# Expert biases copied into PSUM by ScalarE in place of bias products on TensorE

## Chip, cores and metric

One core of one Trainium2 chip runs the whole program in one launch. The metric is the device time of an execution in microseconds (us). The engines named below are PE (TensorE, matrix products; PEld is its weight load), DVE (VectorE), ACT (ScalarE), POOL (GpSimd) and SP (SyncE, which here only issues DMA transfers).

## What is computed

Rows are 4 x 1024 tokens of 128 numbers. A modulated sequence mixer comes first; then each token goes to one of 8 experts. Cut to the part that the change touches:

```python
# x_flat: (4096, 128) tokens; expert e gets at most 1024 of them, tok[e]
h = jnp.einsum('ecd,edh->ech', tok, W1) + b1[:, None, :]       # 128 -> 512
h = _layernorm(h, ln1_g[:, None, :], ln1_b[:, None, :])
h = jax.nn.gelu(h, approximate=False)
out_e = jnp.einsum('ech,ehd->ecd', h, W2) + b2[:, None, :]     # 512 -> 128
...
final = _layernorm(outputs, ln_g, ln_b)                         # per token
x = x + gb * final
```

All numbers are float32, and the biases b1 (8 x 512) and b2 (8 x 128) are not zero.

## The kernel before, in words

**Stages.** Up to about 115 us the program does the mixer; until about 142 us it finds each token's expert, counts places, and builds lists of tokens. The last stage, the expert stage, works through 39 tiles (`MAX_TILES`) of 128 tokens, each of one expert. The stage is a pipeline over tiles in which all engines take part. `RING` is 3: most buffers exist three times, and tile t uses number u = t mod 3. The gathered rows have nine buffers (`XRING`).

**One tile t, in the order of its data.**
- GpSimd issues an indirect gather of the tile's token rows from DRAM (L607), five tiles ahead.
- TensorE transposes them (`rows_in`, L1506, into PSUM bank 4), ScalarE copies the transpose to SBUF (`copy_xt`, L812).
- TensorE multiplies with W1 (`up`, L1516, a 128x512 float32 product in two passes, into PSUM bank u) and adds the bias with a second product (L1520): three bfloat16 parts of b1, a 3 x 512 block `BR1`, against ones.
- VectorE takes mean and variance (L1212, L1234, L1243), GpSimd raises the variance to the power -0.5 (L626, a tiny operation), VectorE writes the normed rows (L1222; semaphore s_nh).
- TensorE transposes them in four pieces into bank 3 (`turn`, L1526), ScalarE applies Gelu with gain and shift per partition in four pieces (`gelu`, L820). The expert's number sits in memory; `act.value_load` (L815) puts it in a register ahead of them.
- TensorE multiplies the four pieces with W2 (`down`, L1535, eight passes, into bank 5 + u) and adds b2 with a product from `BR2` (L1537).
- VectorE takes the statistics of that result (L1215), subtracts and scales it (L1228; semaphore s_fo) and finishes the row (L1239); GpSimd issues the indirect scatter to the output (L616).

**Orders written by hand.** Every engine has its own list, and instructions of a list are issued in order.
- TensorE, `tile_step(t)`: up(t+2), rows_in(t+3), down(t-1), turn(t).
- ScalarE, one turn of its loop: copy_xt(t+3), then gelu(t) with its register load.
- VectorE, `expert_step(t)`: statistics of hidden tile t (waits for s_h), of the result of tile t-3 (waits for s_o), then the normed rows of tile t-1, the first step of the result of tile t-4, means, its last step, and the variances for GpSimd.
- GpSimd, its last loop, step t: the power for step t (waits for the variances), the gather of tile t+5, the scatter of tile t-4. It has no other work in the stage; gathers end with tile 38, so the steps from t = 34 on have none.
- SyncE issues all other transfers of this part in one list; the last of them writes the fourth quarter of the token rows (L469). After that it only waits for the end.

The buffers that the change reuses are `Z` (the gates of the mixer, last read by the transposes that count s_tp2 up to 8) and `St` (chunk states of the mixer).

Of the kernel before, what the change touches and what calls it, by code (L numbers as in the profile page):

```python
# [23 lines left out]
P = 128  # L24
# [6 lines left out]
E, H = 8, 512  # L31
# [54 lines left out]
def adaln_program(nc, x, A_log, B_param, C_param, log_dt, in_w, in_b, out_w, out_b, ln_g, ln_b,  # L86
# [7 lines left out]
    with ctx:  # L94
# [3 lines left out]
        def sem(name):  # L98
            return ctx.enter_context(nc.semaphore(name))
# [75 lines left out]
        part_pb = sb("part_pb", [3 * B, PJ], BF16)  # L175
        below = sb("below", [3 * B, 2])
        rowsel = sb("rowsel", [3 * B, B], BF16)
        gb1 = sb("gb1", [QD, 2, P])
        gb1T = sb("gb1T", [P, 2, E, KC])
        b1n = sb("b1n", [QD, P])  # L180
# [134 lines left out]
        s_gl = sem("final_gates_ready")  # L315
        s_b3 = sem("bias_parts_ready")
        s_br = sem("bias_parts_in_rows")
        s_x0 = [sem(f"first_batch_row_loaded{h}") for h in range(2)]
        s_vx = sem("input_variances_ready")
        s_rx = sem("input_rstds_ready")  # L320
# [81 lines left out]
        def _(sp):  # L402
# [56 lines left out]
            for b in range(B):  # L459
                for h in range(2):  # L460
# [7 lines left out]
                sp.wait_ge(s_pje, 2 * b + 2)  # L468
                sp.dma_start(rows[b * L:(b + 1) * L, 0:D].rearrange("(i p) d -> p i d", p=P),  # L469
                             XF[:, b * IC:(b + 1) * IC, :]).then_inc(s_xf, 16)  # L470

            sp.wait_ge(s_pre, 16 * 2 * B)
            for u in range(RING):
# [161 lines left out]
        def _(act):  # L635
# [172 lines left out]
            def copy_xt(t, u, first):  # L808
# [2 lines left out]
                    act.wait_ge(s_h, t - RING + 1)  # L811
                a.copy(XT[:, u, :], PS[:, 4, 0:P]).then_inc(s_xt, 1)  # L812

            def gelu(t, u, first):
                e = act.value_load(texpi[0:1, bass.ds(t, 1)], min_val=0, max_val=E - 1)  # L815
                act.wait_ge(s_hp, t + 1)
                if not first:
                    act.wait_ge(s_o, t - RING + 1)
                for k in range(KC):
                    a.activation(AT[:, u, k, :], PS[:, 3, P * k:P * k + P], ACT.Gelu,  # L820
                                 bias=gb1T[:, 1, bass.ds(e, 1), k],
                                 scale=gb1T[:, 0, bass.ds(e, 1), k]).then_inc(s_a, 1)
# [2 lines left out]
            act.wait_ge(s_te, 1)  # L825
            for u in range(RING):
                copy_xt(u, u, True)
            for u in range(RING):
                copy_xt(RING + u, u, False)
                gelu(u, u, True)  # L830
            with nc.scalar.Fori(1, MAX_TILES // RING - 1) as i:
                for u in range(RING):
                    copy_xt(RING * i + u + RING, u, False)
                    gelu(RING * i + u, u, False)
            for t in range(MAX_TILES - RING, MAX_TILES):
                gelu(t, t % RING, False)
# [427 lines left out]
        def _(pe):  # L1264
# [247 lines left out]
                return [pe.snap(r, donate=True, min_val=0, max_val=E - 1) for r in regs]  # L1512

            def up(t, u, e, following=None):
                pe.wait_ge(s_xt, t + 1)
                m.matmul(PS[:, u, :], XT[:, u, :], W1s[:, bass.ds(e, 1), :].rearrange("p a h -> p (a h)"),  # L1516
                         start=True, stop=False)
                if following is not None:
                    rows_in(following, following, 1)
                m.matmul(PS[:, u, :], ones3[:], BR1[:, bass.ds(e, 1), :].rearrange("p a h -> p (a h)"),  # L1520
                         start=False, stop=True).then_inc(s_h, 1)

            def turn(t, u):
                pe.wait_ge(s_nh, t + 1)
# [4 lines left out]
            def down(t, u, e, first):  # L1529
                dst = PS[:, 5 + u, 0:D]  # L1530
                if not first:
                    pe.wait_ge(s_fo, t - RING + 1)
                for k in range(KC):
                    pe.wait_ge(s_a, KC * t + k + 1)
                    m.matmul(dst, AT[:, u, k, :], W2s[:, bass.ds(e, 1), k, :].rearrange("p a d -> p (a d)"),  # L1535
                             start=(k == 0), stop=False)
                m.matmul(dst, ones3[:], BR2[:, bass.ds(e, 1), :].rearrange("p a d -> p (a d)"),  # L1537
                         start=False, stop=True).then_inc(s_o, 1)

            def tile_step(t, k, c, e):  # L1540

# [63 lines left out]
```

## Time and profile before

| | |
|---|---|
| Median of 3 runs | 287.15 us (286.02 to 287.5) |
| The profiled execution | 288.67 us, of which the traced span is 286.6 us |
| Busy over the span | PE 254.8 us (89%), DVE 216.1 (75%), POOL 173.8 (61%), ACT 157.8 (55%) |
| Chain of work that ended last, by engine | PE 67%, DVE 8%, POOL 6%, DMA 5%, issue 4% |
| Costliest groups, busy us | L820 ACT 58.6, L626 POOL 30.6, L1535 PE 47.8, L1516 PE 40.7, L607 POOL 41.8, L616 POOL 39.6, L1222 DVE 31.5, L1526 PE 25.5 |

The busy share of an engine is an average over stages with different limits, so it is read by stage. A record's "idle before" tells how long its engine had stood and what ended that; "issue" means that nothing in the profile did. PEq, ACTq and the like are the sequencer of an engine: waits, address arithmetic and register loads, which come in order with the engine's operations but are not counted as busy.

### The profile page before, as it was taken

The numbers are of one execution on the slowest core, as the hardware profiler recorded it, in microseconds if no ns is written. First come the engines' busy times: TensorE is split into PE (matmuls) and PEld (weight loads), VectorE is DVE, ScalarE is ACT, GpSimd is POOL, SyncE is SP. The second block draws the span as 40 slices with busy tenths as digits, with TensorE's granted clock in tenths as the row PEclk, the third lists the DMA queues.
The fourth block names the chain that finished last, engine by engine and source line by source line (L and its number), as shares of the span: only waits on it lengthen the run. The fifth ranks groups of instructions, "written<-read, shape, count | busy, mean of one in ns | idle before, by whom it ended". The sixth has DMA issues, their size and how long they took to land.

```text
span 286.6 us, 6472 instructions
## 1 busy us (share of the span) xinstructions
PE 254.8 (89%) x1755; PEld 166.5 (58%) x1756; DVE 216.1 (75%) x873; ACT 157.8 (55%) x420; POOL 173.8 (61%) x220
## 2 busy tenths in 40 slices
PE   0998899989989999898999999999999999999640
PEld 0555565689967677554446565655566655566530
DVE  7789996988945999898377877767777777778530
ACT  3669757698513687579134554445454445555410
POOL 6669763000750666410576888888888888886560
PEclk9999999999999999999999999999999999999975
DMA  5940189952929699980232223222222222220000
GB/s 149 243 148 1 34 210 281 269 146 54 239 57 350 190 334 310 286 247 2 69 104 78 74 73 85 83 83 72 73 68 76 84 83 78 73 68 27 19 5 0
DMA packets 47313, 35.29 MB, mean 123 GB/s; under 512 B 4582, under 2 KB 42589, under 8 KB 47162
## 3 DMA queue, kind: packets, MB, share of 16 engines
q1 hardware_dynamic: 42312, 24.71, 31.3%
q0 software_dynamic: 3744, 9.77, 11.9%
q10 hardware_dynamic: 1234, 0.53, 0.8%
q8 instruction: 11, 0.18, 0.3%
q14 instruction: 12, 0.10, 0.1%
HBM read 24.34 MB, written 11.08 MB: 124 GB/s over the span
## 4 chain that ended last, share of the span: by engine, by line
PE 67%; DVE 8%; POOL 6%; DMA 5%; issue 4%; SPq 4%; ACT 3%; POOLq 0%; DVEq 0%; ACTq 0%
PE PS L1535 14%; PE PS L1516 12%; PE PS L1526 8%; PE PS L1520 4%; PE PS L1506 3%; PE PS L1270 3%; DMA BIG<-k_pad 3%; PE PS L1415 2%; PE PS L1411 2%; PE PS L1443 2%; DMA X<-in_L_attn_x_dram 2%; POOL rs L535 2%; PE PS L1537 2%; PE PS L1350 2%; PE PS L1320 2%
## 5 line engine op out<-in xcount | busy, mean ns | idle before, releaser
L820 ACT ACTIVATE V<-PS,gb1T 128x128 f32<-128x128 f32 x156 | 58.6, 456 | 59.5 <-PE PS L1526 58.2
L607 POOL DMA_INDIRECT SBk<-rows,idgi x39 | 41.8, 1072 | 22.8 <-DVE idsi L1186 15.2
L1535 PE MATMUL PS<-BIG,V 128*128 x312 | 47.8, 295 | 0.9 <-DVE Wst L1228 0.9
L616 POOL DMA_INDIRECT out_dram<-Wst,idsi x39 | 39.6, 1017 | 11.1 <-DVE Wst L1239 7.4
L1535 PEld LDWEIGHTS PS<-BIG,V 128*128 128x128 f32 x312 | 44.3, 202 | 3.0 <-issue 1.3
L1222 DVE TENSOR_SCALAR V<-PS,mv,rs 128x512 f32<-128x512 f32 x39 | 31.5, 806 | 18.4 <-POOL rs L626 17.8
L1516 PE MATMUL PS<-BIG,V 128*128 x78 | 40.7, 603 | 2.4 <-issue 1.6
L626 POOL TENSOR_TENSOR rs<-ve,half 128x2 f32<-128x2 f32 x42 | 30.6, 728 | 11.0 <-DVE ve L1243 10.1
L1212 DVE BATCH_NORM_STATS2 st<-PS 128x6 f32<-128x512 f32 x39 | 27.1, 694 | 6.5 <-PE PS L1520 6.0
L1526 PE MATMUL PS<-ident,V 128*128 128x128 f32 x156 | 25.5, 286 | 1.7 <-ACT V L820 1.7
L578 POOL TENSOR_TENSOR Hh<-Hh,outb 128x1024 f32<-128x1024 f32 x4 | 9.5, 2415 | 23.7 <-ACT SBk L733 23.7
L1215 DVE BATCH_NORM_STATS2 st<-PS 128x6 f32<-128x128 f32 x39 | 11.5, 296 | 14.3 <-PE PS L1537 14.1
L1520 PEld LDWEIGHTS PS<-BIG,ones 3*128 3x128 bf16 x39 | 3.5, 90 | 29.0 <-issue 29.0
L1526 PEld LDWEIGHTS PS<-ident,V 128*128 128x128 f32 x156 | 16.4, 140 | 4.4 <-ACT V L820 2.0
L585 POOL TENSOR_TENSOR rs<-ve,half 128x4 f32<-128x4 f32 x8 | 8.1, 1017 | 17.6 <-DVE ve L1062 16.5
L1270 PE MATMUL PS<-MOD,ident 128*128 128x512 f32 x40 | 18.1, 594 | 0.0
L535 POOL TENSOR_TENSOR rs<-ve,half 128x4 f32<-128x4 f32 x16 | 16.6, 1038 | 1.3
L812 ACT COPY V<-PS 128x128 f32<-128x128 f32 x39 | 10.6, 273 | 11.2 <-PE PS L1506 10.8
L688 ACT ACTIVATE NR<-Hh,nb,rs 128x128 f32 (+1 forms) x32 | 13.2, 481 | 6.1 <-DVE nb L889 6.1
L1320 PE MATMUL PS<-inwG,NTt 128*128 128x256 f32 x64 | 15.3, 382 | 0.9 <-ACT NTt L694 0.9
L1320 PEld LDWEIGHTS PS<-inwG,NTt 128*128 128x128 f32 x64 | 12.0, 190 | 6.6 <-ACT NTt L694 3.4
L1315 PE MATMUL PS<-row_in,pick 128*128 128x512 f32 x32 | 15.1, 593 | 0.0
(254 smaller groups left out, 517.6 us busy)
## 6 DMA issues: line engine op xcount, KB each, us to landing
BIG<-k_pad SPq DMA_DIRECT2D x32, 256.0 KB, 5.7
BIG<-in_L_ffn_W_dram SPq DMA_DIRECT2D x1, 2048.0 KB, 9.8
rows<-GL SPq DMA_DIRECT2D x4, 512.0 KB, 4.5
rows<-Hh SPq DMA_DIRECT2D x8, 256.0 KB, 4.6
out_dram<-Hh SPq DMA_DIRECT2D x8, 256.0 KB, 4.4
rows<-U SPq DMA_DIRECT2D x4, 512.0 KB, 4.4
X<-in_L_attn_x_dram SPq DMA_DIRECT2D x3, 512.0 KB, 6.4
Wst<-la_rows SPq DMA_DIRECT2D x1, 1024.0 KB, 5.2
```

The lines of the kernel that those rows point to most:

```text
L535: g.tensor_tensor(rs[:, w, h, :], ve[:, w, h, :], half[:, 0:HT], ALU.pow).then_inc(done, 1)
L607: pool.indirect_dma_start(out=XG[:, u, :], out_offset=None, in_=rows, in_offset=bass.IndirectOffsetOnAxis(ap=idgi[:, t:t + 1], axis=0), bo ...
L616: pool.indirect_dma_start(out=out_rows, out_offset=bass.IndirectOffsetOnAxis(ap=idsi[:, t:t + 1], axis=0), in_=FO[:, t % RING, :], in_offs ...
L626: g.tensor_tensor(rs1[:, t % RING, :], ve1[:, t % RING, :], half[:, 0:2], ALU.pow).then_inc(s_rsd1, 1)
L820: a.activation(AT[:, u, k, :], PS[:, 3, P * k:P * k + P], ACT.Gelu, bias=gb1T[:, 1, bass.ds(e, 1), k], scale=gb1T[:, 0, bass.ds(e, 1), k]) ...
L1212: last = v.bn_stats(st1[:, u, 0, :], PS[:, u, :])
L1222: v.tensor_scalar(NH[:, w, :], PS[:, w, :], mv1[:, w, 0, 0:1], rs1[:, w, 0:1], ALU.subtract, ALU.mult).then_inc(s_nh, 1)
L1270: m.matmul(PS[:, bank, :], ident[:], rows, start=True, stop=True)
L1320: last = m.matmul(dst, NTt[:, HT * h + i, :], inwG[:], start=False, stop=True, skip_group_check=True)
L1516: m.matmul(PS[:, u, :], XT[:, u, :], W1s[:, bass.ds(e, 1), :].rearrange("p a h -> p (a h)"), start=True, stop=False)
L1526: last = m.transpose(PS[:, 3, P * k:P * k + P], NH[:, u, P * k:P * k + P], ident[:])
L1535: m.matmul(dst, AT[:, u, k, :], W2s[:, bass.ds(e, 1), k, :].rearrange("p a d -> p (a d)"), start=(k == 0), stop=False)
```

## The change

ScalarE copies the two biases of a tile's expert, already spread over the 128 partitions, into the PSUM bank; the products with W1 and W2 then accumulate onto that (start=False), and the two bias products of the tile are left out.

- SyncE loads b1 and b2 once, spread over all partitions, into the space of `Z` and `St`: 2 MB and 0.5 MB, at the end of its list (semaphore s_bs, which ScalarE waits for ahead of copy_xt(3)).
- `seed_hidden(t+3)` stands between copy_xt(t+3) and gelu(t): a register load, a wait until the normed rows of tile t are written (they read the same bank), and a 128x512 copy from SBUF into PSUM.
- In gelu(t), behind its own register load, comes a wait for s_fo and a 128x128 copy into bank 5 + u. The first three tiles have neither seed and keep their bias products.
- up(t) waits for s_sh in addition to s_xt; down(t) waits for s_so in place of s_fo.

```diff
--- before.py
+++ after.py
@@ -175,6 +175,8 @@
         part_pb = sb("part_pb", [3 * B, PJ], BF16)
         below = sb("below", [3 * B, 2])
         rowsel = sb("rowsel", [3 * B, B], BF16)
+        B1R = Z[:].rearrange("p i b d -> p (i b d)").rearrange("p (e h) -> p e h", e=E)
+        B2R = St[:].rearrange("p i g b -> p (i g b)").rearrange("p (e d) -> p e d", e=E)
         gb1 = sb("gb1", [QD, 2, P])
         gb1T = sb("gb1T", [P, 2, E, KC])
         b1n = sb("b1n", [QD, P])
@@ -315,6 +317,9 @@
         s_gl = sem("final_gates_ready")
         s_b3 = sem("bias_parts_ready")
         s_br = sem("bias_parts_in_rows")
+        s_bs = sem("bias_rows_broadcast")
+        s_sh = sem("hidden_bank_seeded")
+        s_so = sem("out_bank_seeded")
         s_x0 = [sem(f"first_batch_row_loaded{h}") for h in range(2)]
         s_vx = sem("input_variances_ready")
         s_rx = sem("input_rstds_ready")
@@ -469,6 +474,12 @@
                 sp.dma_start(rows[b * L:(b + 1) * L, 0:D].rearrange("(i p) d -> p i d", p=P),
                              XF[:, b * IC:(b + 1) * IC, :]).then_inc(s_xf, 16)
 
+            sp.wait_ge(s_tp2, 2 * B)
+            sp.dma_start(B1R.rearrange("p e h -> p (e h)"),
+                         bass.AP(tensor=b1.tensor, offset=0, ap=[[0, P], [1, E * H]])).then_inc(s_bs, 16)
+            sp.dma_start(B2R.rearrange("p e d -> p (e d)"),
+                         bass.AP(tensor=b2.tensor, offset=0, ap=[[0, P], [1, E * D]])).then_inc(s_bs, 16)
+
             sp.wait_ge(s_pre, 16 * 2 * B)
             for u in range(RING):
                 sp.wait_ge(s_sc[u], 16 * (MAX_TILES // RING))
@@ -811,8 +822,17 @@
                     act.wait_ge(s_h, t - RING + 1)
                 a.copy(XT[:, u, :], PS[:, 4, 0:P]).then_inc(s_xt, 1)
 
+            def seed_hidden(t, u):
+
+                e = act.value_load(texpi[0:1, bass.ds(t, 1)], min_val=0, max_val=E - 1)
+                act.wait_ge(s_nh, t - RING + 1)
+                a.copy(PS[:, u, :], B1R[:, bass.ds(e, 1), :].rearrange("p a h -> p (a h)")).then_inc(s_sh, 1)
+
             def gelu(t, u, first):
                 e = act.value_load(texpi[0:1, bass.ds(t, 1)], min_val=0, max_val=E - 1)
+                if not first:
+                    act.wait_ge(s_fo, t - RING + 1)
+                    a.copy(PS[:, 5 + u, 0:D], B2R[:, bass.ds(e, 1), :].rearrange("p a d -> p (a d)")).then_inc(s_so, 1)
                 act.wait_ge(s_hp, t + 1)
                 if not first:
                     act.wait_ge(s_o, t - RING + 1)
@@ -825,12 +845,15 @@
             act.wait_ge(s_te, 1)
             for u in range(RING):
                 copy_xt(u, u, True)
+            act.wait_ge(s_bs, 32)
             for u in range(RING):
                 copy_xt(RING + u, u, False)
+                seed_hidden(RING + u, u)
                 gelu(u, u, True)
             with nc.scalar.Fori(1, MAX_TILES // RING - 1) as i:
                 for u in range(RING):
                     copy_xt(RING * i + u + RING, u, False)
+                    seed_hidden(RING * i + u + RING, u)
                     gelu(RING * i + u, u, False)
             for t in range(MAX_TILES - RING, MAX_TILES):
                 gelu(t, t % RING, False)
@@ -1512,13 +1535,18 @@
                 return [pe.snap(r, donate=True, min_val=0, max_val=E - 1) for r in regs]
 
             def up(t, u, e, following=None):
+                seeded = not isinstance(t, int) or t >= RING
                 pe.wait_ge(s_xt, t + 1)
-                m.matmul(PS[:, u, :], XT[:, u, :], W1s[:, bass.ds(e, 1), :].rearrange("p a h -> p (a h)"),
-                         start=True, stop=False)
+                if seeded:
+                    pe.wait_ge(s_sh, t - RING + 1)
+                last = m.matmul(PS[:, u, :], XT[:, u, :], W1s[:, bass.ds(e, 1), :].rearrange("p a h -> p (a h)"),
+                                start=not seeded, stop=seeded, skip_group_check=True)
                 if following is not None:
                     rows_in(following, following, 1)
-                m.matmul(PS[:, u, :], ones3[:], BR1[:, bass.ds(e, 1), :].rearrange("p a h -> p (a h)"),
-                         start=False, stop=True).then_inc(s_h, 1)
+                if not seeded:
+                    last = m.matmul(PS[:, u, :], ones3[:], BR1[:, bass.ds(e, 1), :].rearrange("p a h -> p (a h)"),
+                                    start=False, stop=True, skip_group_check=True)
+                last.then_inc(s_h, 1)
 
             def turn(t, u):
                 pe.wait_ge(s_nh, t + 1)
@@ -1529,13 +1557,15 @@
             def down(t, u, e, first):
                 dst = PS[:, 5 + u, 0:D]
                 if not first:
-                    pe.wait_ge(s_fo, t - RING + 1)
+                    pe.wait_ge(s_so, t - RING + 1)
                 for k in range(KC):
                     pe.wait_ge(s_a, KC * t + k + 1)
-                    m.matmul(dst, AT[:, u, k, :], W2s[:, bass.ds(e, 1), k, :].rearrange("p a d -> p (a d)"),
-                             start=(k == 0), stop=False)
-                m.matmul(dst, ones3[:], BR2[:, bass.ds(e, 1), :].rearrange("p a d -> p (a d)"),
-                         start=False, stop=True).then_inc(s_o, 1)
+                    last = m.matmul(dst, AT[:, u, k, :], W2s[:, bass.ds(e, 1), k, :].rearrange("p a d -> p (a d)"),
+                                    start=(first and k == 0), stop=(not first and k == KC - 1), skip_group_check=True)
+                if first:
+                    last = m.matmul(dst, ones3[:], BR2[:, bass.ds(e, 1), :].rearrange("p a d -> p (a d)"),
+                                    start=False, stop=True, skip_group_check=True)
+                last.then_inc(s_o, 1)
 
             def tile_step(t, k, c, e):
 
```

## Rows read from the trace of the kernel before

**Rows 1.** Chain of waits around one tile: start us, us, what.

```profile
163.89 0.86 PE PS L1516 x2
164.75 0.32 PE PS L1520
165.07 0.26 PE PS L1506
165.33 0.89 PE PS L1535 x8
166.22 0.16 PE PS L1537
166.38 0.58 PE PS L1526 x4
```

**Rows 2.** Timeline of GpSimd: start us, us, engine, line, operation, [idle before <-releaser].

```profile
138.17 1.29 POOL L607 DMA_INDIRECT SBk<-rows,idgi  x1 [15.20 <-DVE idsi L1186]
...
155.93 0.72 POOL L626 TENSOR_TENSOR rs<-ve,half 128x2 f32<-128x2 f32 x1 [1.52 <-DVE ve L1243]
```

**Rows 3.** GpSimd's groups, 155.9 to 256.1: count | busy us, mean ns | idle us, releasers.

```profile
L607 POOL DMA_INDIRECT SBk<-rows,idgi x30 | 32.2, 1074 | 5.6 <-issue 5.6
L616 POOL DMA_INDIRECT out_dram<-Wst,idsi x30 | 30.4, 1012 | 9.2 <-DVE Wst L1239 7.4 <-issue 1.8
L626 POOL TENSOR_TENSOR rs<-ve,half 128x2 f32<-128x2 f32 x30 | 21.9, 732 | 2.3 <-DVE ve L1243 1.5
```

**Rows 4.** Stretches: us, busy of PE PEld DVE ACT POOL (count), clock, DMA.

```profile
155.90:256.10 100.20, 98.73 (x525) 61.38 (x525) 75.39 (x272) 50.58 (x153) 84.55 (x90) 1.00 0.26 76
...
266.00:270.00 4.00, 2.31 (x15) 1.64 (x13) 2.76 (x12) 2.13 (x6) 1.74 (x3) 1.00 0.05 16
...
272.00:275.20 3.20, 3.20 (x16) 2.74 (x15) 1.07 (x6) 1.25 (x4) 1.40 (x2) 0.54 0.04 12
```

**Rows 5.** Two lines of ScalarE, whole span: ns min/median/max, first and last start.

```profile
L765 ACT COPY U<-PS x8: 592/592/605, 100.0 to 124.7; 128x512 f32<-128x512 f32 x8
...
L815 ACTq TENSOR_LOAD <-texpi x39: 273/279/492, 147.7 to 269.8; - x39
```

**Rows 6.** Timeline of ScalarE in one tile of the stage.

```profile
161.02 1.50 ACT L820 ACTIVATE V<-PS,gb1T 128x128 f32<-128x128 f32 x4 [1.45 <-PE PS L1526]
162.41 0.28 ACT L812 COPY V<-PS 128x128 f32<-128x128 f32 x1
```

**Rows 7.** ScalarE's queue in that tile: ns min/median/max, first and last start.

```profile
L815 ACTq SEQ_ASSERT  x1: 18/18/18, 162.9 to 162.9; - x1
...
L818 ACTq ALU_OP  x1: 35/35/35, 160.8 to 160.8; - x1
```

**Rows 8.** Timeline of ScalarE and TensorE, first and last tiles of the stage.

```profile
147.68 0.27 ACT L812 COPY V<-PS 128x128 f32<-128x128 f32 x1 [1.87 <-PE PS L1506]
...
148.64 1.50 ACT L820 ACTIVATE V<-PS,gb1T 128x128 f32<-128x128 f32 x4 [0.69 <-PE PS L1526]
...
154.75 1.50 ACT L820 ACTIVATE V<-PS,gb1T 128x128 f32<-128x128 f32 x4 [1.41 <-PE PS L1526]
...
259.84 1.50 ACT L820 ACTIVATE V<-PS,gb1T 128x128 f32<-128x128 f32 x4 [1.46 <-PE PS L1526]
...
270.92 0.66 PE L1526 MATMUL PS<-ident,V 128*128 128x128 f32 x4 [1.73 <-ACT V L820]
```

**Rows 9.** Costliest groups of the page: VectorE's NH.

```profile
L1222 DVE TENSOR_SCALAR V<-PS,mv,rs 128x512 f32<-128x512 f32 x39 | 31.5, 806 | 18.4 <-POOL rs L626 17.8
```

**Rows 10.** Chain of waits near the end of the program.

```profile
271.58 1.65 PE PS L1535 x8
273.22 0.23 PE PS L1537
```

**Rows 11.** Timeline of SyncE's queue: its last transfer.

```profile
125.32 0.36 SPq L469 DMA_DIRECT2D rows<-U  x1
```

**Rows 12.** DMA issues: engine, operation, count, KB each, median us to landing.

```profile
Wst<-la_rows SPq DMA_DIRECT2D x1, 1024.0 KB, 5.2
```

## Prediction

> **What bounds the kernel now.** I name tile t's steps so: up(t) (L1516, bias L1520), rows_in (L1506), NH(t) (VectorE, L1222), turn(t) (L1526), gelu(t) (L820), down(t) (L1535, bias L1537), o(t) its result, pow(t) (GpSimd, L626). I read first the chain of waits. It runs over TensorE for nearly the whole expert stage, and a tile of it shows up 0.86, bias 0.32, rows_in 0.26 and down 0.89, then 0.16 for the second bias and 0.59 for turn [rows 1]: 3.1 us. That looks like a TensorE bound from which the change takes 0.32 + 0.16 = 0.48 us a tile.
>
> I then asked who else is full. GpSimd starts pow(4) at 155.93 after 1.52 us of waiting [rows 2], and from there to 256.1 it does 30 of each of its three things [rows 3]: 100.2 / 30 = 3.34 us a step. Its groups add up to 21.9 (pow) + 32.2 (gather issues) + 30.4 (scatter issues) = 84.5 us busy; the idle time beside them is 5.6 + 9.2 + 2.3 us, of which one wait for VectorE is 1.5 us [rows 3]. What is called a wait of L616 for VectorE (7.4 us in 24 times) is 0.31 us each, the same as where "issue" is named (1.8 us, the other 6), and the code orders that scatter behind a step that had already ended: it is GpSimd's own gap. So GpSimd issues pow, gather, scatter and the next pow with no free moment: it sets 3.34 us a tile. TensorE needs 3.1 and is busy for 98.7 of 100.2 us [rows 4], because it is paced and its waits lie inside down. The chain follows an engine that is nearly full, not the one that sets the pace. The change touches no GpSimd instruction, so from 155.9 to 256.1 its best possible gain is nothing. What is left are the steps ahead of 155.9 and those behind 256.1, and what the change adds.
>
> **TensorE, removed.** 36 of 39 bias products of each kind go: 0.32 and 0.16 us each [rows 1], 17 us in all. About 31 pairs of them lie in the GpSimd-paced stretch and give nothing. Only those of the last steps can count.
>
> **ScalarE, added.** Per tile a 128x512 and a 128x128 copy into PSUM and a second register load. The 128x512 copy from PSUM to SBUF takes 592 ns at L765; the 128x128 one 0.28 us [rows 5, 6]. From SBUF into PSUM no row shows it; bounds 0.5 and 0.7, I take 0.59, since length sets it. ScalarE is busy for only 50.6 of 100.2 us [rows 4], so by shares it has room. But its instructions issue in order and the register loads stand between them. From the first gelu of a tile to copy_xt (L812) is 162.41 - 161.02 = 1.39 us [rows 6]. The load behind copy_xt takes 0.28 [rows 5] and its check starts 0.5 us behind that copy's start [rows 6, 7]; the wait's register step and the address take another 0.2 to 0.25 (L818 at 160.8, gelu at 161.02 [rows 6, 7]). So the hidden seed starts 0.75 to 0.85 us behind copy_xt, I take 0.80. The second load starts only once that seed is issued: the out seed is 0.80 behind it, longer than the copy itself (0.59). The first gelu is 0.25 behind. A ScalarE round becomes 1.39 + 0.80 + 0.80 + 0.25 = **3.24 us**, against GpSimd's 3.34. Bounds: 2.5 if loads run ahead of the copies (then only the copies count: 1.39 + 0.5 + 0.25 + 0.25), and 3.65 if both loads take the longest seen, 0.49 [rows 5]. Nearest is the steady load of 0.28. The new queue order also delays TensorE: up(t+3) now waits for its seed. In the round the seed ends 1.07 - 0.59 = 0.48 us ahead of gelu(t), up starts at about gelu(t) - 0.4 and needs 1.12 us unpipelined, down(t) ends 2.0 us behind gelu(t)'s start and turn(t+1) 2.6, under 3.24: TensorE then has slack and ScalarE is the second ring.
>
> The Trainium skill speaks against this in "DMA: Bandwidth & Descriptors", section "Latency and other measured facts": a tensor_load has a floor of about 600 ns. By that the round would be an estimated 3.9 us and the change would cost some 20 us. The trace has 279 ns as the median of 39 loads [rows 5]; the measurement decides, and no number here uses the page's.
>
> **Head.** The first seed waits for copy_xt(3) at 147.68 [rows 8]: it starts at 148.45 to 148.5 and ends 149.1, and up(3), which now follows turn(0) at once, waits for that. gelu(0), at 148.64 now, comes behind its second load at 149.3, 0.7 later. Its successors follow every 3.0 us (no out seeds yet), so gelu(2) starts at 155.5 in place of 154.75 [rows 8]. down(1) ends 0.45 later, since TensorE has caught up by the bias products; pow(4) moves from 155.93 to about 156.4. Bounds: 0 if the first loads cost nothing, 1.0 if their longer first time (0.49) recurs.
>
> **Middle.** GpSimd goes on at 3.34 a step: pow(34) at about 256.6. ScalarE starts 0.76 late but runs at 3.24: gelu(34) would be at 155.5 + 32 x 3.24 = 259.2. It can't be ahead of NH(34): pow 0.73, NH 0.81 [rows 9] and a gap, 1.6 in all, seed 0.2 to start, then 0.8 and 0.25 more make pow(34) + 2.84 = 259.4. Now it is at 259.84 [rows 8].
>
> **Tail.** Behind the last gather GpSimd needs 0.73 + 1.01 and gaps, about 2 us a step [rows 3], and sets nothing. gelu(35) follows by 3.24. From there no seed stands in front: gelu(36) and gelu(37) follow by 1.50 + 0.3 (last part of down) + 0.59 + 0.25 = 2.64 each, and turn(38) 1.55 behind gelu(37): 10.1 us behind gelu(34), so 269.5 against 270.92 [rows 8], 1.4 us earlier. down(37)'s bias product is on the chain of waits there (0.23 [rows 10]): 1.65. With a round of 3.26 the same sum gives 1.25. I take **1.4 us** earlier at the end of the program.
>
> **Broadcasts.** SyncE issues its last transfer now at 125.32 [rows 11]; 2.5 MB follow it. At the rate of the like broadcast, 1 MB in 5.2 us [rows 12], they need 13 us, until 139 to 142; the first seed needs them at 147.7. Who is queued behind them: nothing on SyncE's queue; the first gather, on GpSimd's, is issued at 138.17 [rows 2] and may share their end: bounds 0 and 1.5 us (half of the 3 us of overlap), I take 0, since they are nearly through by then.
>
> **Sum.** Against the profiled execution (288.67 = span 286.60 + 2.07): -1.4, so 287.3. That execution lies 1.5 us above the median of the runs; I put the change on the median: 287.15 - 1.4 = **285.7 us**.
>
> **The rivals.**
> *ScalarE's round becomes the bound (slower).* It has 0.10 us of room in 3.34, and every 0.01 of its round moves gelu(34) by 0.32. End against now: -1.4 at 3.25, +0.2 at 3.30, +1.5 at 3.34; from there GpSimd waits too, and at 3.40 it is +3.4: 290.5 us. For it: 1.6 us of the round are two register loads with their checks that no row shows in this order. Against it: each part was taken as it stands in the trace.
> *The clock helps.* Over 272 to 275.2 the granted clock is 0.54, nearly all at 1.2 GHz, after TensorE had been busy for 2.31 of 4.00 us over 266 to 270 [rows 4]; down(37) takes 1.65 us there, against 0.89 at 2.4 GHz [rows 1, 10]. If it and part of down(38) come ahead of the fall, another 0.8 to 1 us goes: -2.4, 284.7 us.
> *The clock hurts.* TensorE's busy share in the middle falls from 98% to 2.6 / 3.34 = 78%, in pieces. At 1.2 GHz its 2.6 us would be 1.65 / 0.89 = 1.85 times that, 4.8: over 3.34, +44 us, 331 us. Against it: 58% busy over 266 to 270 kept 2.4 GHz [rows 4]. The Trainium skill, "TensorE: Matmul & The Clock Gate", section "A second HAM failure mode: psum-queue depth-cycling", tells of such a kernel whose short idle gaps between groups made the clock swing.
> *The chain is right and TensorE the bound.* Then 0.48 x 35 = 17 us go: 270 us. Against it GpSimd's full 100 us [rows 3].
> *Broadcasts delay the first gathers:* +1.5 on top, about 287.2 us.
>
> **How the numbers follow.** Round of 3.29 or less (forecast): 0.52, giving -1.7 to -0.1. Round of 3.29 to 3.34: 0.15, up to +1.5. Above it: 0.15. Clock helps 0.10, clock hurts 0.03, chain right 0.02, broadcasts 0.03. About 0.5% (1.44 us) is what a measurement of this kernel can tell from no change. Faster by more: 0.30 of the forecast's 0.52, the helping clock and the chain: 0.42. Slower: 0.15 + 0.03 and 0.02 for a head worse than counted: 0.20. Rest 0.38. The range goes from 284.3 (clock helps, round at its floor) to 290.0 (round of 3.38).
>
> **What would show it.** Right: GpSimd's steps stay at 3.34 from about 156.4 to 256.6 with no wait; L1516 idles for its seed; ScalarE's first gelus are 3.2 to 3.3 apart until gelu(34) at 259.4 to 260; seeds start 0.8 behind the instruction ahead of them; TensorE's busy share is near 78% at a granted clock of 1.00. Wrong: GpSimd waiting for L1243 in the middle (ScalarE's round is the bound), GpSimd's steps under 3.3, or a clock below 1.00 before 265.

## The result and the profile after

The changed kernel takes 285.68 us (median of 20 runs) against 286.97 us (20 runs of the kernel before): a ratio of 0.9957, 95% interval 0.9942 to 0.9972, so 1.2 us faster, 0.8 to 1.7. One of the 20 executions took 1246.28 us; nothing here tells why, and the ratio and the interval leave it out. The profiled execution took 285.54 us, its span 283.7 us.

The page of the kernel after: the span, the engines' shares of the chain of work that ended last, and the costliest groups of up (L1542) and of the hidden seed (L829) as line, engine, operation, count | busy us, mean ns | idle us before, with what ended it.

```profile
span 283.7 us, 6601 instructions
...
PE 29%; POOL 27%; DVE 16%; issue 12%; DMA 5%; SPq 4%; ACT 3%; DVEq 0%; POOLq 0%; ACTq 0%
...
L1542 PE MATMUL PS<-BIG,V 128*128 x78 | 43.5, 640 | 12.1 <-ACT PS L829 8.3
...
L829 ACT COPY PS<-Z 128x512 f32 x36 | 21.3, 591 | 17.5 <-DVE V L1245 15.0
```

Before, 67% of the chain lay on TensorE; now it is spread: TensorE 29%, GpSimd 27%, VectorE 16%. The hidden seed itself takes 591 ns, as the copy in the other direction does (592 ns [rows 5]), and ScalarE idles 17.5 us ahead of the seeds, 15.0 of it for VectorE's NH (L1245).

GpSimd's groups over the thirty steps from pow(4) to pow(34), then where the first gather and pow(4) stand in its timeline (start us, us; idle before in brackets). They answer to [rows 3] and [rows 2].

```profile
L618 POOL DMA_INDIRECT SBk<-rows,idgi x30 | 32.2, 1074 | 5.6 <-issue 5.6
L627 POOL DMA_INDIRECT out_dram<-Wst,idsi x30 | 30.4, 1012 | 9.2 <-DVE Wst L1262 7.7 <-issue 1.5
L637 POOL TENSOR_TENSOR rs<-ve,half 128x2 f32<-128x2 f32 x30 | 21.9, 732 | 2.3 <-DVE ve L1266 1.5
```

```profile
137.62 1.29 POOL L618 DMA_INDIRECT SBk<-rows,idgi  x1 [15.20 <-DVE idsi L1209]
...
156.14 0.72 POOL L637 TENSOR_TENSOR rs<-ve,half 128x2 f32<-128x2 f32 x1 [1.48 <-DVE ve L1266]
```

Busy, counts and gaps are those of before to 0.1 us, with 0.3 us behind each gather and ahead of each scatter. The thirty steps took 100.15 us; before, 100.19.

The stretches of after: us, busy time of PE, PEld, DVE, ACT and POOL (count), granted clock, DMA. They answer to [rows 4].

```profile
156.10:256.30 100.20, 88.32 (x463) 59.42 (x463) 73.24 (x272) 76.92 (x217) 84.55 (x91) 1.00 0.26 76
...
266.00:270.00 4.00, 2.27 (x19) 1.98 (x18) 1.78 (x7) 2.23 (x8) 2.46 (x3) 1.00 0.10 35
270.00:272.00 2.00, 1.94 (x13) 1.48 (x12) 1.09 (x7) 1.32 (x4) 1.29 (x2) 1.00 0.06 19
```

TensorE's busy time in the middle fell from 98.7 to 88.3 us with no gain in pace and at a granted clock of 1.00; ScalarE's rose from 50.6 to 76.9.

Last, the waits of that stretch (who waits <- for whom: total us, count, mean us).

```profile
ACT PS L829 <- DVE V L1245: 14.4, 24, 0.8
...
PE PS L1542 <- ACT PS L829: 6.7, 23, 0.8
```

In 23 tiles up now waits for its seed, and in 24 the seed waits for NH, which waits for GpSimd's pow. The new waits form a ring that GpSimd drives.

The trace splits at GpSimd: everything up to its first gather (the front), from there to pow(4) (head), thirty steps (middle), from pow(34) to the last scatter (tail).

| us | front | head | middle | tail | profiled execution |
|---|---|---|---|---|---|
| before | 138.17 | 17.76 | 100.19 | 22.81 | 288.67 |
| after | 137.62 | 18.52 | 100.15 | 19.75 | 285.54 |

So the head lost 0.8 us, the middle is unchanged, and the tail gained 3.1. The front's 0.55 is no effect of the change: over the thirteen traces told of here it lies anywhere from 137.4 to 140.1. The gain in the tail is what had to be explained: 1.4 was expected.

### The profile page after: what moved, and what is told of

The parts are those of the page before. It is cut to its first block, busy times and chain, and to the rows that moved or that the text cites. A ratio compares the mean times of both kernels' runs of the same rounds, so it can differ in the third digit from the quotient of the medians.

```text
span 283.7 us, 6601 instructions
## 1 busy us (share of the span) xinstructions
PE 239.1 (84%) x1683; PEld 162.4 (57%) x1684; DVE 214.0 (75%) x873; ACT 187.7 (66%) x492; POOL 173.8 (61%) x220
## 4 chain that ended last, share of the span: by engine, by line
PE 29%; POOL 27%; DVE 16%; issue 12%; DMA 5%; SPq 4%; ACT 3%; DVEq 0%; POOLq 0%; ACTq 0%
POOL out_dram L627 11%; POOL rs L637 9%; PE PS L1293 3%; DVE Wst L1262 3%; DVE Wst L1251 3%; PE PS L1438 3%; PE PS L1434 2%; DMA BIG<-k_pad 2%; PE PS L1466 2%; PE PS L1542 2%; DMA X<-in_L_attn_x_dram 2%; POOL SBk L618 2%; POOL rs L546 2%; PE PS L1373 2%; PE PS L1343 2%
## 5 line engine op out<-in xcount | busy, mean ns | idle before, releaser
L1542 PE MATMUL PS<-BIG,V 128*128 x78 | 43.5, 640 | 12.1 <-ACT PS L829 8.3
L1245 DVE TENSOR_SCALAR V<-PS,mv,rs 128x512 f32<-128x512 f32 x39 | 31.5, 807 | 26.1 <-POOL rs L637 26.0
L1563 PEld LDWEIGHTS PS<-BIG,V 128*128 128x128 f32 x312 | 42.2, 190 | 14.4 <-issue 12.2
L1563 PE MATMUL PS<-BIG,V 128*128 x312 | 48.1, 294 | 0.9 <-ACT V L840 0.9
L829 ACT COPY PS<-Z 128x512 f32 x36 | 21.3, 591 | 17.5 <-DVE V L1245 15.0
L1554 PE MATMUL PS<-ident,V 128*128 128x128 f32 x156 | 24.8, 281 | 4.5 <-ACT V L840 1.7
L1542 PEld LDWEIGHTS PS<-BIG,V 128*128 128x128 f32 x78 | 11.6, 188 | 20.7 <-issue 20.5
L1554 PEld LDWEIGHTS PS<-ident,V 128*128 128x128 f32 x156 | 17.0, 141 | 8.7 <-DVE V L1245 6.5
```

The lines of the kernel that those rows point to most:

```text
L1245: v.tensor_scalar(NH[:, w, :], PS[:, w, :], mv1[:, w, 0, 0:1], rs1[:, w, 0:1], ALU.subtract, ALU.mult).then_inc(s_nh, 1)
L1542: last = m.matmul(PS[:, u, :], XT[:, u, :], W1s[:, bass.ds(e, 1), :].rearrange("p a h -> p (a h)"), start=not seeded, stop=seeded, skip_gr ...
L1554: last = m.transpose(PS[:, 3, P * k:P * k + P], NH[:, u, P * k:P * k + P], ident[:])
L1563: last = m.matmul(dst, AT[:, u, k, :], W2s[:, bass.ds(e, 1), k, :].rearrange("p a d -> p (a d)"), start=(first and k == 0), stop=(not firs ...
```

## The experiments

The first four ran beside eleven runs of the kernel before on one chip (median 288.09), the second four beside 35 (288.18), the last three beside 23 (286.89). Ratios are against these.

**No bias products at all.** L1516 and the last part of L1535 close their banks, L1520 and L1537 are gone, and there is no seed.

```
-                         start=True, stop=False)
-                m.matmul(PS[:, u, :], ones3[:], BR1[...], start=False, stop=True).then_inc(s_h, 1)
+                         start=True, stop=True)      # L1516; then_inc(s_h, 1) on it
...
-                m.matmul(dst, ones3[:], BR2[...], start=False, stop=True).then_inc(s_o, 1)
```

> The kernel before with all 78 bias products left out and nothing in their place (the expert biases are not added). My theory (GpSimd paces the middle at 3.34 us a step): the steps of L626 stay 3.34 us apart from about 156 to 256, and only the tiles ahead of and behind that gain: 1.5 to 2.5 us less than before, so the change's whole gain and a little more, since no seed delays the first tiles. Rival (TensorE is the bound, as the chain of waits has it): 0.48 us x 39 = 17 to 19 us less, steps of 2.7 us.

Measured: 284.55 us, ratio 0.9895 (0.9856 to 0.9934). Front 137.37, head 16.81, middle 100.19, tail 20.75 us. The first gather and pow(4) in its timeline of GpSimd:

```profile
137.37 1.29 POOL L607 DMA_INDIRECT SBk<-rows,idgi  x1 [15.18 <-DVE idsi L1186]
...
154.18 0.72 POOL L626 TENSOR_TENSOR rs<-ve,half 128x2 f32<-128x2 f32 x1 [1.18 <-DVE ve L1243]
```

This is the most that taking bias products off TensorE can bring: nothing in the middle, and 3.0 us in all by the ratio (1.9 to 4.1; 3.5 by the medians), not the 17 us that the chain of waits promised. It is more than the 1.5 to 2.5 expected: the head is 0.95 us shorter, so bias products do cost something there, which I had not counted. The granted clock fell in this tail too, to 0.50 over 268 to 270 us: the last two down steps took 3.17 us together, against 2.46 in the changed kernel's trace. So its 20.75 us compare with tails of before in which the clock fell, and having less work on TensorE didn't keep the clock up.

**One more copy on ScalarE per tile.** In seed_hidden, ahead of the seed, a 128x512 copy to a spare tile.

```
                 act.wait_ge(s_nh, t - RING + 1)
+                a.copy(junk[:, 0], B1R[:, bass.ds(e, 1), :]...)
                 a.copy(PS[:, u, :], B1R[:, bass.ds(e, 1), :]...).then_inc(s_sh, 1)
```

> The changed kernel with one more 128x512 copy a tile on ScalarE, ahead of each hidden seed, into an unused buffer: some 0.5 us more on ScalarE's round. If that round is the 3.24 us of the prediction, it becomes 3.74, over GpSimd's 3.34: +12 to +14 us against the changed kernel. If the round is what the changed kernel's trace suggests (1.39 + 0.25 + 0.79 + 0.30 = 2.75 us), it becomes 3.25 and stays just hidden: within 1 us of the changed kernel, with L637 still 3.34 apart.

Measured: 294.32 us, ratio 1.0225 (1.0186 to 1.0265). Head 20.42, middle 101.78, tail 24.33. ScalarE's timeline of a tile (start us, us; L831 is the extra copy):

```profile
205.28 1.49 ACT L843 ACTIVATE V<-PS,gb1T 128x128 f32<-128x128 f32 x4
206.66 0.27 ACT L824 COPY V<-PS 128x128 f32<-128x128 f32 x1
207.38 0.62 ACT L831 COPY junk<-Z 128x512 f32 x1 [0.46 <-issue]
207.91 0.58 ACT L832 COPY PS<-Z 128x512 f32 x1
208.43 0.26 ACT L838 COPY PS<-St 128x128 f32 x1
208.63 1.49 ACT L843 ACTIVATE V<-PS,gb1T 128x128 f32<-128x128 f32 x4
```

From gelu to gelu 3.35 us (the mean of the middle is 101.78 / 30 = 3.39). ScalarE was made the bound and the middle lengthened by only 1.6 us: the changed kernel's own round must lie well under 3.34. Neither theory's number came. The extra copy puts its 0.53 us into the round, and junk, the first copy behind copy_xt, starts 0.72 us behind it, where the seed of the kernel without scatters (below) starts 0.44 behind; that is more than I allowed.

**The kernel before and the changed one, each without scatters.** The scatter of a finished tile is left out of GpSimd's step, so the expert rows aren't written; the waits on it go too.

```
-                if t > RING:
-                    scatter(t - RING - 1)
...
-                    if rounds is not None:
-                        dve.wait_ge(s_sc[w], 16 * rounds)
```

> The kernel before without the 39 scatters (expert rows are computed but not written). GpSimd's step falls from 3.34 to about 2.0 us. My theory: TensorE then paces at its 3.1 us: 30 x 0.24 = 7 us less in the middle, and 2 to 4 us at the end where the last scatters go, 9 to 11 in all. Rival (TensorE was the bound already): the middle stays as it is, 2 to 4 us less in all.

> The changed kernel without the 39 scatters. With ScalarE's round at 2.75 and TensorE at 2.6 a tile the steps come down to 2.75 to 2.9 us: some 10 us less than the kernel before without scatters, which is what the change is worth where GpSimd does not pace. If ScalarE's round is 3.24, the steps stay near 3.24 and the two kernels without scatters end within 3 us of each other, the changed one later.

Measured: before without scatters 280.37 us (0.975, 0.9718 to 0.9782), after without scatters 270.65 us (0.9413, 0.9381 to 0.9444). The first is 7.2 us less by the ratio, under the 9 to 11 expected; the difference between the two is the 10 us expected. The middle of each (columns as above), before first:

```profile
157.20:252.50 95.30, 93.83 (x512) 57.96 (x512) 74.11 (x271) 50.11 (x151) 53.64 (x61) 1.00 0.22 62
```

```profile
157.35:245.80 88.45, 82.21 (x453) 57.50 (x453) 73.17 (x271) 75.20 (x211) 53.70 (x61) 1.00 0.23 66
```

With GpSimd at 53.6 us busy, the kernel before goes at 95.27 / 30 = 3.18 us a tile (3.1 expected) with TensorE busy for 93.8 of 95.3, and the changed one at 88.44 / 30 = 2.95 (2.75 to 2.9 expected). The same edit is worth 9.7 us here and 1.2 with the scatters in. This is the plainest evidence for the reading of [rows 3]: the saving is real, and GpSimd covers it.

A tile of ScalarE in the changed kernel without scatters:

```profile
206.45 1.51 ACT L838 ACTIVATE V<-PS,gb1T 128x128 f32<-128x128 f32 x4
207.83 0.28 ACT L821 COPY V<-PS 128x128 f32<-128x128 f32 x1
208.27 0.59 ACT L827 COPY PS<-Z 128x512 f32 x1 [0.16 <-issue]
209.00 0.27 ACT L833 COPY PS<-St 128x128 f32 x1
209.22 1.51 ACT L838 ACTIVATE V<-PS,gb1T 128x128 f32<-128x128 f32 x4
```

Here ScalarE waits for almost nothing, and its round is 209.22 - 206.45 = 2.77 us. That is one of the short ones: the rounds in the middle of this trace run from 2.75 to 3.05 us, with one of 3.6 to 3.9 in every nine, and the mean is the 2.95 above.

**Hidden seeds only from tile 6 on.** The first three seeds, in tiles 3 to 5, are left to bias products; the wait for the broadcasts moves behind them.

```
             for u in range(RING):
                 copy_xt(RING + u, u, False)
-                seed_hidden(RING + u, u)
                 gelu(u, u, True)
...
-                seeded = not isinstance(t, int) or t >= RING
+                seeded = not isinstance(t, int) or t >= 2 * RING
```

> The changed kernel with hidden seeds only from tile 6 on; tiles 3 to 5 keep their bias product for the hidden bank as tiles 0 to 2 do, and ScalarE waits for the broadcasts later. In the changed kernel's trace GpSimd reaches its unbroken row of steps 0.76 us later, counted from its first gather, than in the kernel before. If that delay comes from the first seeds and is carried by GpSimd to the end, this kernel is 0.6 to 0.9 us faster than the changed one (2.0 us faster than before). Rival (the delay is another's, or made up behind): no difference from the changed kernel.

Measured: 286.31 us, ratio 0.9937 (0.991 to 0.9965). Head 17.78 us, that of before: the first three seeds are the whole loss of the head. The trace shows that; in the times the gain over the changed kernel is less sure: the medians differ by 0.7 us (286.31 against 287.02), but the twelve executions of this kernel spread from 284.79 to 288.19, and the intervals of the two ratios overlap.

**The changed kernel again,** as the partner of the last on this chip.

> The changed kernel itself, beside the others of this group: 1.0 to 1.5 us less than before.

Measured: 287.02 us, ratio 0.9966 (0.9939 to 0.9993). Head 18.53, middle 100.17, tail 19.76, which repeats the first trace to 0.02 us. Its front was 140.13. Part of that shows in its windows, where the granted clock was below 1.00 over 60 to 80 us, as otherwise only in the trace with late seeds (front 139.58):

```profile
60.00:80.00 20.00, 17.66 (x419) 17.06 (x414) 16.73 (x47) 15.01 (x40) 4.37 (x2) 0.91 0.48 123
```

**A filling product behind turn(36) and turn(37)**, in the kernel before and in the one with late seeds. It writes bank 4, which nobody needs any more, and keeps TensorE busier ahead of the last tiles.

```
                 if not final:
                     turn(t, u)
+                if static and t >= MAX_TILES - 3 and not final:
+                    fill(4, MOD[:, 0].rearrange("p b d -> p (b d)"), 1)
```

> The kernel before with one unused 128x512 float32 product (0.86 us) behind turn(36) and one behind turn(37), into a bank that is free, where TensorE stands idle for 0.88 and 1.73 us. If TensorE's clock often falls ahead of the last two down steps and costs up to 0.75 us each, holding it gives 0.7 to 1.5 us less than before, and the granted clock is 1.00 until the last product. Rival (the clock at the end costs nothing that counts, or falls all the same): 0 to +0.4 us.

> Late seeds and the two unused products together. If both theories hold: 2 us less than before from the first and 0 to 0.7 us from the second (its clock held longer already in the changed kernel's trace), so 2.0 to 2.7 us less. If the clock does not matter: as the kernel with late seeds.

Measured: 287.75 us (0.999, 0.9966 to 1.0013) and 286.14 us (0.9941, 0.9911 to 0.997). In both profiled executions the clock held to the last products, and the tails were 20.93 and 19.74 us. The times hardly moved: the filled kernel before is 0.3 us under the plain one by the ratio (from 1.0 less to 0.4 more), not the 0.7 to 1.5 expected, and late seeds with fills can't be told from late seeds alone. That the fills gain time isn't shown. They don't hold the tail up either: gelu(36) and gelu(37) start 9.13 and 12.18 us behind pow(34) with them, and 9.13 and 12.17 in the unfilled trace below.

**The kernel before, once more.**

> The kernel before once more, one profile, for the spread of its end. From gather 0 to L626's step 4, 17.76 us again, and 100.2 us to step 34, since both are set by fixed work. The end behind step 34, 22.81 us in the first trace, holds 1.5 us of a TensorE clock at 1.2 GHz over the last two down steps: if that fall is an accident of the execution, this time may show 20.9 to 21.5 us at a clock of 1.00; if it belongs to the kernel, 22.8 again.

Measured: 288.35 us; front 138.30, head 17.78, middle 100.28, tail 22.26. Its stretches (granted clock third from the right), and TensorE and ScalarE around a tile of its tail:

```profile
266.00:270.00 4.00, 2.16 (x13) 1.63 (x13) 2.36 (x13) 2.46 (x7) 1.74 (x2) 0.98 0.10 33
270.00:272.00 2.00, 1.91 (x9) 1.91 (x10) 0.00 (x0) 0.66 (x3) 1.75 (x2) 0.50 0.01 4
```

```profile
259.92 1.10 PE L1535 MATMUL PS<-BIG,V 128*128 x8
...
260.95 0.22 PE L1537 MATMUL PS<-BIG,ones 3*128 x1
...
261.11 0.66 PE L1526 MATMUL PS<-ident,V 128*128 128x128 f32 x4
...
261.93 1.51 ACT L820 ACTIVATE V<-PS,gb1T 128x128 f32<-128x128 f32 x4 [1.38 <-PE PS L1526]
```

The clock fell in the second trace of before too, at 269.8 us (1.2 GHz), after TensorE was busy for 2.16 of 4.00 us; the changed kernel held 2.4 GHz over the same 270 to 272 after 2.27 of 4.00.

**The out seed alone, and the late hidden seed alone.** Each keeps the other bias product.

```
-                seed_hidden(RING + u, u)                        # out seed alone
-                    seed_hidden(RING * i + u + RING, u)
-                seeded = not isinstance(t, int) or t >= RING
+                seeded = False
...
-                if not first:                                   # late hidden seed alone
-                    act.wait_ge(s_fo, t - RING + 1)
-                    a.copy(PS[:, 5 + u, 0:D], B2R[...]...).then_inc(s_so, 1)
```

> The changed kernel with only the out seeds (128x128): the bias product of the hidden bank stays, and there is no hidden seed and no second register load. If the hidden seed in the queue of the first tiles is what costs 0.77 us at the head, the head is 17.8 us again. Its out seed saves TensorE 0.16 us a tile, which only the last three or four tiles can turn into time: 0.3 to 0.9 us less than before in all. If the out seed were the costly part, it would be slower than the changed kernel.

> Hidden seeds from tile 6 on, the bias product of the result kept for all tiles, so one copy and one more register load a tile. It saves TensorE 0.32 us a tile. If the gain at the end comes from TensorE's part between two gelus (up, bias), this keeps most of the late kernel's gain: 1.2 to 1.8 us less than before; if it comes from the result's bias product (in the chain of the last tiles three times, 0.16 each), 0.5 us or less.

Measured: out seed alone 285.92 us (0.9959, 0.9934 to 0.9985), head 17.82, tail 19.95; late hidden seed alone 286.34 us (0.9983, 0.9962 to 1.0004), head 17.77, tail 20.54. The clock held in both traces, so they compare with the filled kernel before (20.93): -0.98 for the out seed, -0.39 for the hidden one. The expectation had it the other way round. A tile of the tail with the out seed alone:

```profile
260.32 1.09 PE L1561 MATMUL PS<-BIG,V 128*128 x8
...
261.25 0.60 PE L1552 MATMUL PS<-ident,V 128*128 128x128 f32 x4
...
262.02 1.50 ACT L840 ACTIVATE V<-PS,gb1T 128x128 f32<-128x128 f32 x4 [0.44 <-PE PS L1552]
```

Without the bias product turn starts 261.25 - 260.32 = 0.93 us behind down, and gelu 0.77 behind turn; with it (the fence above) 1.19 and 0.82. A product that the chain of waits lists at 0.16 us [rows 1], and this tile's timeline at 0.22, costs 0.31 from down to gelu where it stands between down and turn. Over gelu(34) to gelu(37) the out seed alone gains 0.83 us, in steps of some 0.3, 0.2 and 0.3. So most of the tail's gain is the out seed's (0.98 of 1.18 us), and it leaves the head as it was; the hidden seed costs 0.76 us in the head and adds 0.2 in the tail. By these parts the small copy alone (-0.9) is worth more than both copies (-0.4), and its medians agree (-0.97). Its ratio against before (0.9959) and that of the changed kernel (0.9957, 0.9966) don't tell the two apart.

## Why the prediction was right, and where it wasn't

**The bound: right.** GpSimd's step stayed at 3.34 us, with the products and without them (100.15 against 100.19, and 100.19 with no bias product at all), and only taking work from GpSimd let the edit show (9.7 us). The rival that the chain of waits is right, 17 us, is refuted by the run without bias products.

**ScalarE's round: right in its verdict, its size wrong.** I forecast 1.39 + 0.80 + 0.80 + 0.25 = 3.24 us. (Two small slips in that passage: the lower bound given as 2.5 adds up to 2.39, and the 1.07 in TensorE's slack is 0.80 + 0.25 = 1.05.) At full speed the tile without scatters shows 1.38 + 0.44 + 0.73 + 0.22 = 2.77, and 2.95 is the mean. The out seed and the last step were about right; the term that failed is the start of the hidden seed behind copy_xt, 0.44 in place of 0.80. The queue shows part of it. The register load that belongs to the seed, and then ScalarE's timeline of that tile in the changed kernel:

```profile
L827 ACTq TENSOR_LOAD <-texpi x1: 276/276/276, 207.3 to 207.3; - x1
```

```profile
206.15 1.50 ACT L840 ACTIVATE V<-PS,gb1T 128x128 f32<-128x128 f32 x4
207.53 0.27 ACT L823 COPY V<-PS 128x128 f32<-128x128 f32 x1
207.98 0.59 ACT L829 COPY PS<-Z 128x512 f32 x1 [0.17 <-DVE V L1245]
208.76 0.27 ACT L835 COPY PS<-St 128x128 f32 x1 [0.19 <-issue]
208.98 1.50 ACT L840 ACTIVATE V<-PS,gb1T 128x128 f32<-128x128 f32 x4
```

The load starts at 207.3, 0.2 us *before* copy_xt (207.53): the queue seems to hand copy_xt on while the last part of gelu is running and to go ahead to the load. I had read the same time in [rows 6, 7] (a check 0.5 us behind the copy's start) as a time that a seed must always wait. In the tile with the extra copy the hidden seed's load starts at 206.7, level with copy_xt (206.66) as in [rows 6, 7], and the first copy behind it comes 0.72 later; the out seed's load there starts at 207.5, 0.4 us ahead of the hidden seed (207.91), and the out seed follows that by 0.52. What decides whether a load gets ahead of the copy in front of it isn't shown. So the rival of the slower side, ScalarE as the bound, had about 0.4 us of room (3.34 against the mean of 2.95) and not 0.10; its chance of 0.15 was too high. In the middle, the seed waits for NH instead (14.4 us in 24 tiles), which costs nothing.

The Trainium skill ("DMA: Bandwidth & Descriptors", section "Latency and other measured facts") gives a tensor_load a floor of about 600 ns. The trace doesn't agree: 276 ns here, 279 in [rows 5].

**Head: the sign right, the size wrong.** Expected +0.45, measured +0.76 and again +0.75. The changed kernel's timeline of its first tiles:

```profile
147.18 0.27 ACT L823 COPY V<-PS 128x128 f32<-128x128 f32 x1 [1.92 <-PE PS L1529]
...
148.06 0.59 ACT L829 COPY PS<-Z 128x512 f32 x1 [0.61 <-issue]
...
148.89 1.12 PE L1542 MATMUL PS<-BIG,V 128*128 x2 [1.36 <-ACT PS L829]
...
151.93 1.50 ACT L840 ACTIVATE V<-PS,gb1T 128x128 f32<-128x128 f32 x4 [0.53 <-PE PS L1554]
...
153.99 0.23 PE L1566 MATMUL PS<-BIG,ones 3*128 x1
...
154.97 1.50 ACT L840 ACTIVATE V<-PS,gb1T 128x128 f32<-128x128 f32 x4 [0.82 <-PE PS L1554]
```

The seed starts 0.88 us behind copy_xt(3) (0.80 expected) and up(3) waits 1.36 us for it. gelu(2) starts at 154.97, which is 17.35 us behind the first gather against 16.58 in [rows 8, 2]: 0.77 later, as forecast (0.75). What failed is the next clause, that TensorE has caught up by the bias products: o(1), the bias product at 153.99 here, is still one of tiles 0 to 2, and its gelu is late already. So the 0.3 taken off again never came, and pow(4) is late by all of gelu's delay. Late seeds give the 0.75 back in the trace; the medians differ by 0.7 us, within their spread.

**Tail: the mechanism right, the sum too small for the trace, too large for the seeds.** The starts in after:

```profile
256.29 0.73 POOL L637 TENSOR_TENSOR rs<-ve,half 128x2 f32<-128x2 f32 x1
...
259.00 1.50 ACT L840 ACTIVATE V<-PS,gb1T 128x128 f32<-128x128 f32 x4
...
261.75 1.50 ACT L840 ACTIVATE V<-PS,gb1T 128x128 f32<-128x128 f32 x4
...
264.70 1.50 ACT L840 ACTIVATE V<-PS,gb1T 128x128 f32<-128x128 f32 x4 [1.28 <-PE PS L1554]
...
267.43 1.50 ACT L840 ACTIVATE V<-PS,gb1T 128x128 f32<-128x128 f32 x4 [1.06 <-PE PS L1554]
...
276.04 0.98 POOL L627 DMA_INDIRECT out_dram<-Wst,idsi  x1 [0.30 <-issue]
```

gelu(34) starts at 259.00 (259.4 to 260 forecast), 2.71 us behind pow(34), at the floor that NH sets (2.84 forecast), and gelu(35), (36) and (37) follow by 2.75, 2.95 and 2.73. I had 3.24, 2.64 and 2.64: the sum behind gelu(34) comes out the same (8.43 against 8.52) because two terms were wrong in opposite directions. Without the seeds but with the clock held, the filled kernel before has 3.04, 3.56 and 3.05. Held against held, the tail is 20.93 -> 19.75: 1.2 us gained. Against the profiled execution it is 3.1, and the other 1.9 are not the seeds' work: some 0.8 of it is the clock (next), and 1.1 a late phase of that trace, in which gelu(34) to gelu(37) came 1.1 to 1.2 us later behind pow(34) than in both other traces of before (3.72 against 2.53 for gelu(34)); why isn't shown. I had laid the sum on that one execution.

**The clock helps (0.10): in the two traces it came; its share of the gain is not shown.** Two of two plain traces of before lost the clock ahead of the last products, and neither trace of the changed kernel did. But the plain trace with late seeds lost it, and so did the one with no bias products at all. down(37) in the chain of waits of after:

```profile
268.99 0.65 PE PS L1554 x4
269.65 0.91 PE PS L1563 x8
```

It takes 0.91 us in place of 1.65 [rows 10]. The price of the fall, with the trace that fell less the one that held, is 22.26 - 20.93 = 1.3 us in the kernel before and 21.07 - 19.74 = 1.3 with late seeds (which fell in its plain trace and held with the filling product). How often it happens can only be guessed from the mean granted clock that each execution lists: it is either 0.980 or less, or 0.982 or more. A low mean tells that the clock fell in some busy stretch, not in which (the second trace of after, at 0.977, lost it at 60 to 80 us and held it at the end).

| kernel (chips together) | executions with mean clock up to 0.980 | their median | median of the others |
|---|---|---|---|
| before | 36 of 69 | 288.28 | 286.81 |
| after | 4 of 31 | 287.16 | 286.22 |
| before, filled | 4 of 12 | 288.13 | 287.16 |
| late seeds | 5 of 12 | 287.37 | 285.67 |

The rows mix chips, 19 of the 31 executions of after come from the chip of the result, where no clocks are listed for before, and the one of 1246 us is left out. Only one chip has both: that of the second four, with 24 of 35 before (288.44 against 287.07) and 3 of 12 after. If the change made 0.69 - 0.25 = 0.44 of the executions change class there, at 1.4 us each, that is an estimated 0.6 us; head and tail add 0.76 - 1.18 = -0.4. Together 1.0 us, and the medians differ by 1.16. Without the three slowest executions of before (289.81 and above) it is 21 of 32, and the estimate 0.5. By it, about half of the gain on that chip would come from the clock. This is argued, not shown: it rests on twelve executions, late seeds have 5 of 12 low and no bias products 4 of 6, and on the chip of the last three the out seed alone gains 0.97 us in the medians with 0.94 of it in head and tail at a held clock. The 0.4 us of the seeds themselves aren't separated by the executions of high clock alone on that chip (286.96 against 287.07), whose spread is a microsecond. The fills bring the low executions of before from 24 of 35 to 4 of 12, an estimated 0.5 us, and the medians differ by 0.4, within the noise; they leave the late seeds where they were. Whether the busier middle of before does end in a fall more often, and why, isn't shown.

**The clock hurts (0.03): refuted.** TensorE at 88% busy in pieces kept 1.00 throughout the middle. The share is above my 78% because I counted up by the chain's pieces, 0.86 us for its two products, while their busy records overlap and are longer: 640 ns each here, 603 before.

**Broadcasts (0.03): no cost.** They landed 8.4 and 9.0 us behind their issues, one right behind the other; my 13 us for both was too long, the first gather waits for VectorE as before (15.20 us idle in both), and with late seeds, which have the same broadcasts, the head is that of before.

**The sum.** 285.7 forecast, 285.68 measured. That is closer than the working deserves. Head and tail together were to give -1.4, and with the clock held they gave -0.4; the other 0.8 us no trace pair gives: by the estimate above most of it is the clock, which the forecast left to a rival, and it stays open. So the term that was mis-sized is the -1.4 for the end of the program, laid on one trace with a fallen clock and a late phase, and that the time landed on the forecast is luck in part. The right mechanism and the right order of size are what the prediction can claim, and the range held.

**Versions that are probably better than the changed kernel.** Seeds from tile 6 on: 286.31 us against 287.02 for the changed kernel and 288.18 for the one before on the same chip, ratio 0.9937 (0.991 to 0.9965); it is faster than before, and over the changed kernel the gain is plain in the head only. The out seed alone (285.92 us, ratio 0.9959) has no hidden copy and no second register load, doesn't need the 2 MB of b1 (its run still loaded them), and loses nothing in the head. The two were not run on one chip.

## What to carry to other kernels

Look for an engine that has no free moment, its own gaps counted, before you believe the chain of waits: here the chain lay on TensorE and GpSimd set the pace, and the same edit was worth 9.7 us with GpSimd relieved and 1.2 without. When work goes to an idle engine, price its whole queue in order, but let a register load overlap what the queue has already handed on; and begin such work behind the start-up, where nothing yet covers it. For differences under 1%, compare the lists of granted clocks as well as the medians, try each half of a change alone, and lay a sum on more than one trace of the kernel before.

## What the runs showed of the hardware

- A register load in ScalarE's queue can start while earlier instructions of that queue are still to start: 0.2 us ahead of the copy queued before it in the changed kernel and without scatters, level with it in the kernel before and with the extra copy. In the first case the next copy starts 0.44 us behind a 0.27 us copy's start, in the last 0.72.
- A copy of 128x512 from SBUF into PSUM takes 591 ns on ScalarE and the one from PSUM into SBUF 592; 128x128 takes 0.27 us either way. In the run with the extra copy, the same 128x512 block takes 618 ns into SBUF and 582 into PSUM (36 of each).
- A product of 3x128 that the chain lists at 0.16 us cost 0.31 us from down to gelu where it stood between down and turn.
- Tails in which the granted clock fell to 1.2 GHz near the end are 1.3 us longer than tails in which it held (22.26 against 20.93, 21.07 against 19.74), each pair with and without fills. The mean granted clock differs from one execution to the next of one kernel: 36 of 69 of before were at 0.980 or less.
